# Patch embedding from turned planes without a DRAM round trip, merged with the attention's preparations

### Which function is being tuned?

```python
# x (32, 3, 96, 96), txt (32, 128, 256), W (768, 256), all f32
patches = lax.conv_general_dilated_patches(inputs, filter_shape=[16, 16], window_strides=[16, 16], ...)
patches = patches.reshape(B, -1, C * PATCH * PATCH)      # a plain reshape of (channel-and-pixel, patch) to (36, 768)
h = jnp.einsum('bnf,fh->bnh', patches, W)
h = jnp.concatenate([h, txt], axis=1)
h = h + attn(_layernorm(h, axis=-1), Wq, bq, Wk, bk, Wv, bv, Wo, bo)
h = h + ffn(_layernorm(h, axis=-1), ...)                 # 2 shared and 8 routed experts, top 2
```

### What does the change do?

- The DRAM tensor `patches` goes. A block of 128 columns of the reordered planes is turned on PE (96 planes in, 128 features out), six blocks to a patch row of all planes, twelve rows ("lines") in all. DVE and ACT copy half of each line into `turned`, whose columns are tokens in the order line, plane. Nine tiles of 128 such tokens are multiplied with W as soon as their lines are there.
- The token order now is line-major, so the store to `patch_h` is cut into 18 pieces, half of them issued by SP and half by ACT.
- The attention's preparations stand in the same stage: its weights, biases and text are loaded directly after W; weight maximum, scales, the turned weights and text statistics are worked on between the patch steps. `tok_w` and `w_in` lie in the space of `w1s`.
- Patch rows' statistics are taken from the nine product tiles, finished with two roots on POOL, and put as two more columns (`STAT` = 258) beside each row before it is stored; the load back, first of 4 images, then of 28, brings them along. The stage ends with the first load; POOL waits for the second in the attention.
- The fills of `e_p` and `zeros` move into the attention's beginning.

```diff
+    sb = lambda n, s, d=F32: ctx.enter_context(nc.sbuf_tensor(n, s, d))
+    T["h_text"] = sb("h_text", [P, NB, D])
+    T["h_patch"] = sb("h_patch", [NPATCH, NB, STAT])
...
+    T["xT"] = [sb(f"xT{i}", [P, 2, KD, SEQ + 2 * HALF], F16) for i in range(2)]
...
+def front(nc, x, W, txt, A, T, w1s):
+    PLANES = BATCH * CHANNELS
+    LINES = IMAGE * IMAGE // FLAT
+    TOK = PLANES * LINES
+    NT = TOK // P
+    KC = FLAT // P
+    HK = KC // 2
+    PIECES = 2
+    IN_PIECE = BATCH // PIECES
+    FIRST_BACK = 4
+    TURNED = {n: [t for t in range(NT) if -(-(t + 1) * P // PLANES) - 1 == n] for n in range(LINES)}
+    SEGMENTS = []
+    for n in range(LINES):
+        a = n * PLANES
+        while a < (n + 1) * PLANES:
+            z = min((n + 1) * PLANES, (a // P + 1) * P)
+            SEGMENTS.append((n, a, z))
+            a = z
...
+        ordered = sb("ordered", [PLANES, IMAGE * IMAGE])
+        arena = sb("front_arena", [P, KC * TOK + NT * STAT])
+        planes = arena[0:PLANES, 0:IMAGE * IMAGE]
+        turned = arena[:, 0:KC * TOK].rearrange("p (k t) -> p k t", k=KC)
+        h_rows = arena[:, KC * TOK:].rearrange("p (t d) -> p t d", d=STAT)
+        later = w1s[:].rearrange("p s n k c -> p (s n k c)").bitcast(F32)
+        tok_w = later[:, 0:KC * D].rearrange("p (k d) -> p k d", d=D)
+        w_in = later[:, KC * D:(KC + 4 * KD) * D].rearrange("p (n k d) -> p n k d", n=4, k=KD)
...
         dst = ordered[:].rearrange("p (i j y x) -> p y i j x", i=PATCH, j=PATCH, y=GRID)
+        def half_of(n, half):
+            cols = t_ps[half][:, 0:HK * PLANES].rearrange("p (k c) -> p k c", k=HK)
+            return turned[:, half * HK:(half + 1) * HK, n * PLANES:(n + 1) * PLANES], cols
         with nc.Block() as block:
...
             @block.sync
             def _(sp):
...
+                for n in range(GRID // 2):
+                    own = slice(2 * n * BAND, 2 * (n + 1) * BAND)
+                    sp.dma_start(planes[:, own], x_v[:, own]).then_inc(plane_in[n], 16)
+                sp.dma_start(tok_w, W.rearrange("(k p) d -> p k d", p=P)).then_inc(tok_in, 16)
                 for n, name in enumerate(("Wq", "Wk", "Wv", "Wo")):
...
+                    sp.dma_start(w_in[:, n], A[name].rearrange("(m p) c -> p m c", p=P)).then_inc(attn_in, 16)
                 with nc.allow_non_contiguous_dma(reason="256 biases onto partitions"):
                     for n, name in enumerate(("bq", "bk", "bv")):
...
+                        sp.dma_start(b_in[:, n], A[name].rearrange("(m p) -> p m", p=P)).then_inc(attn_in, 16)
+                sp.dma_start(bo[:], A["bo"].partition_broadcast(P)).then_inc(attn_in, 16)
+                for q in range(PIECES):
+                    own = slice(q * IN_PIECE, (q + 1) * IN_PIECE)
+                    sp.dma_start(text[:, own], txt[own].rearrange("b p d -> p b d")).then_inc(text_in[q], 16)
+                sp.wait_ge(S["stats_placed"], 1)
+                by_line = T["patch_h"].rearrange("(p n) d -> n p d", n=LINES)
+                for n, a, z in SEGMENTS[0::2]:
+                    sp.dma_start(by_line[n, a - n * PLANES:z - n * PLANES, :], h_rows[a % P:a % P + z - a, a // P, :]).then_inc(h_stored, 16)
+                sp.wait_ge(h_stored, 16 * len(SEGMENTS))
+                for n, own in enumerate((slice(0, FIRST_BACK), slice(FIRST_BACK, BATCH))):
+                    sp.dma_start(h_patch[:, own], T["patch_h"].rearrange("(b p) d -> p b d", p=NPATCH)[:, own]).then_inc(T["patch_back"][n], 16)
+                sp.wait_ge(T["patch_back"][0], 16)
...
             @block.gpsimd
             def _(g):
                 g.memset(text[:, BATCH:], 0.0)
...
+                g.memset(stats[:, BATCH:], 1.0)
+                g.memset(h_patch[:, BATCH:], 0.0)
...
+                g.wait_ge(S["bigs"], 1)
+                g.partition_all_reduce(big_all[:], big[:], P, bass.bass_isa.ReduceOp.max).then_inc(S["reduced"], 1)
+                g.wait_ge(S["eps_done"], 1)
+                g.tensor_tensor(rstd[:], rstd[:], expo[:], ALU.pow).then_inc(S["root_done"], 1)
+                g.wait_ge(S["eps_done"], 2)
+                g.tensor_tensor(p_rstd[:], p_rstd[:], expo[:, 0:NT], ALU.pow).then_inc(S["root_done"], 1)
...
             @block.vector
             def _(dve):
...
+                def copies(first, last):
+                    for n in range(first, last):
+                        dve.wait_ge(S["turned_v"], n + 1)
+                        to, cols = half_of(n, 0)
+                        dve.tensor_copy(to, cols).then_inc(S["copied_v"], 1)
+                def patches(first, last):
+                    for t in range(first, last):
+                        dve.wait_ge(S["copied"], t + 1)
+                        dve.bn_stats(p_stats[:, t, :], h_rows[:, t, 0:D]).then_inc(S["bn_done"], 1)
+                def texts(q):
+                    dve.wait_ge(text_in[q], 16)
+                    for b in range(q * IN_PIECE, (q + 1) * IN_PIECE):
+                        dve.bn_stats(stats[:, b, :], text[:, b, :]).then_inc(S["bn_done"], 1)
                 for n, y in enumerate(range(0, GRID, 2)):
...
+                    dve.wait_ge(plane_in[n], 16)
+                    dve.tensor_copy(dst[:, y], src[:, y]).then_inc(S["reordered_v"], 1)
+                copies(0, 4)
+                dve.wait_ge(attn_in, 16 * 8)
+                dve.tensor_reduce(big[:, 0:4], w_in.rearrange("p n k d -> p n (k d)"), AX, ALU.max, apply_absolute_value=True)
+                dve.tensor_reduce(big[:, 4:7], b_in[:], AX, ALU.max, apply_absolute_value=True).then_inc(S["bigs"], 1)
+                copies(4, 8)
+                patches(0, 3)
+                dve.wait_ge(S["reduced"], 1)
...
+                copies(8, LINES)
+                dve.wait_ge(S["consts_done"], 1)
+                for i in range(2):
+                    for n in range(2):
+                        dve.memset(T["v_p"][i][n * HALF:(n + 1) * HALF, HI, :, n, HD:VW], 1.0)
+                for q in range(PIECES - 1):
+                    texts(q)
+                for n in range(4):
+                    dve.wait_ge(S["w_high"], n + 1)
+                    flat = lambda part: w[:, n, part].rearrange("p k d -> p (k d)")
+                    dve.scalar_tensor_tensor(flat(LO), w_ps[n][:, :], w_scale[:, n:n + 1], flat(HI), ALU.mult, ALU.subtract).then_inc(S["w_low"], 1)
+                texts(PIECES - 1)
+                dve.wait_ge(S["bn_done"], 3 + BATCH)
+                moments_of(dve, stats[:], mean, rstd, gap, S["links"], 0)
+                dve.tensor_scalar(rstd[:], rstd[:], 1.0 / D, LN_EPS, ALU.mult, ALU.add).then_inc(S["eps_done"], 1)
+                patches(3, NT)
+                dve.wait_ge(S["bn_done"], NT + BATCH)
+                moments_of(dve, p_stats[:], p_mean, p_rstd, p_gap, S["links"], 3)
+                dve.tensor_copy(h_rows[:, :, D], p_mean[:])
...
             @block.scalar
             def _(act):
+                def copies(first, last):
+                    for n in range(first, last):
+                        act.wait_ge(S["turned_a"], n + 1)
+                        to, cols = half_of(n, 1)
+                        act.activation(to, cols, ACT.Copy).then_inc(S["copied_a"], 1)
+                        for t in TURNED[n - 1] if n else ():
+                            rows_out(t)
+                def rows_out(t):
+                    act.wait_ge(S["embedded"], t + 1)
+                    act.activation(h_rows[:, t, 0:D], h_ps[t % 2][:, 0:D], ACT.Copy).then_inc(S["copied"], 1)
                 for n, y in enumerate(range(1, GRID, 2)):
...
+                    act.wait_ge(plane_in[n], 16)
+                    act.activation(dst[:, y], src[:, y], ACT.Copy).then_inc(S["reordered_a"], 1)
+                copies(0, LINES)
+                for t in TURNED[LINES - 1]:
+                    rows_out(t)
+                act.wait_ge(S["chain"], 6)
+                for n in range(4):
+                    act.wait_ge(S["w_turned"], n + 1)
+                    act.activation(w[:, n, HI].rearrange("p k d -> p (k d)"), w_ps[n][:, :], ACT.Copy, scale=w_scale[:, n:n + 1]).then_inc(S["w_high"], 1)
+                act.wait_ge(S["stats_placed"], 1)
+                by_line = T["patch_h"].rearrange("(p n) d -> n p d", n=LINES)
+                for n, a, z in SEGMENTS[1::2]:
+                    act.dma_start(by_line[n, a - n * PLANES:z - n * PLANES, :], h_rows[a % P:a % P + z - a, a // P, :]).then_inc(h_stored, 16)
...
             @block.tensor
             def _(pe):
...
+                def turn(n):
+                    for half, (done, copied) in enumerate((("turned_v", "copied_v"), ("turned_a", "copied_a"))):
+                        if n:
+                            pe.wait_ge(S[copied], n)
+                        for k in range(HK):
+                            at = n * FLAT + (half * HK + k) * P
+                            mm = pe.transpose(t_ps[half][:, k * PLANES:(k + 1) * PLANES], ordered[:, at:at + P], T["ident"][0:PLANES, 0:PLANES])
```

(147 more changed lines are left out.)

151 lines of the change are left out of this document (27 added, 124 removed).

### Where does the old version spend its time?

How to read it: one execution, slowest core, us unless ns; L and a number is a source line. 1 busy time by engine, 2 the same in 40 slices (tenths; PEclk the granted TensorE clock), 3 DMA queues, 4 the chain that set the end, 5 groups by cost and what they waited for, 6 DMA issues and landing times.

```text
span 1891.2 us, 47222 instructions
## 1 busy us (share of the span) xinstructions
PE 1659.4 (88%) x16099; PEld 1386.9 (73%) x16163; DVE 1352.4 (72%) x2702; ACT 825.5 (44%) x1647; POOL 719.6 (38%) x656
## 2 busy tenths in 40 slices
PE   0718999999999999255899999999999999999997
PEld 0606676767767676155688888889888888888886
DVE  0458989898989898668677687756556556556686
ACT  2004555555555555333434376544344344344342
POOL 0067767777676766063565150000000000000476
PEclk9959999999999999555899999999999999999999
DMA  7631010000000010433676374321111111111465
GB/s 172 212 100 49 25 45 24 28 24 38 31 28 24 24 45 25 128 114 114 207 244 228 136 239 142 108 73 46 49 48 47 49 48 47 50 47 48 130 192 177
DMA packets 123598, 170.36 MB, mean 90 GB/s; under 512 B 11916, under 2 KB 107996, under 8 KB 123324
## 3 DMA queue, kind: packets, MB, share of 16 engines
q1 hardware_dynamic: 113708, 142.82, 23.5%
q0 software_dynamic: 9840, 26.88, 4.4%
HBM read 102.55 MB, written 67.11 MB: 90 GB/s over the span
## 4 chain that ended last, share of the span: by engine, by line
PE 46%; DVE 2%; issue 1%; POOL 1%; DMA 1%; ACT 0%; POOLq 0%; DVEq 0%; ACTq 0%
PE f_ps L1448 8%; PE f_ps L1449 8%; PE f_ps L1450 8%; PE f_y L1460 7%; PE f_y L1462 7%; PE f_y L1461 7%; PE f_t L1436 1%; POOL f_arena L1729 1%; DMA f_arena<-y_rows,slot 1%; DMA out_dram<-f_arena 0%; DVE f_hl L1585 0%; DVE w1r L1242 0%; DVE f_arena L1625 0%; DVE f_hh L1583 0%; DVE w2r L1242 0%
## 5 line engine op out<-in xcount | busy, mean ns | idle before, releaser
L620 POOL TENSOR_TENSOR kbd<-qk,head_of 128x1312 f16<-128x1312 f16 x130 | 305.6, 2371 | 121.5 <-DVE qk L670 121.5
L1729 POOL DMA_INDIRECT f_arena<-y_rows,slot x82 | 85.4, 1042 | 678.8 <-DMA y_rows<-f_out 650.3
L1535 ACT ACTIVATE f_hf<-f_ps,b1T_r,scale_r 128x256 f32<-128x256 f32 x384 | 195.7, 559 | 304.0 <-PE f_ps L1450 303.9
L1535 ACT ACTIVATE f_hf<-f_ps,b1T_s,scale_s 128x256 f32<-128x256 f32 (+1 forms) x336 | 169.1, 555 | 226.0 <-PE f_ps L1450 199.2
L1448 PE MATMUL f_ps<-f_xh,w1r 128*128 128x256 f16 x768 | 209.5, 273 | 1.3 <-issue 1.3
L1460 PE MATMUL f_y<-w2r,f_hh 128*128 x768 | 209.5, 273 | 0.0
L1450 PE MATMUL f_ps<-f_xh,w1r 128*128 128x256 f16 x768 | 209.5, 273 | 0.0
L1461 PE MATMUL f_y<-w2r,f_hh 128*128 x768 | 209.5, 273 | 0.0
L1462 PE MATMUL f_y<-w2r,f_hl 128*128 x768 | 209.5, 273 | 0.0
L1449 PE MATMUL f_ps<-f_xl,w1r 128*128 128x256 f16 x768 | 209.5, 273 | 0.0
L1460 PE MATMUL f_y<-w2s,f_hh 128*128 128x256 f16 x656 | 179.8, 274 | 4.1 <-DVE f_out L1606 4.1
(11 more groups left out here) (299 smaller groups left out, 3951.9 us busy)
## 6 DMA issues: line engine op xcount, KB each, us to landing
f_arena<-in_L_ffn_W_r_dram SPq DMA_DIRECT2D x64, 512.0 KB, 5.0
slot_rows<-attn_zeros SPq DMA_DIRECT2D x16, 784.0 KB, 3.3
f_rows<-slot_rows SPq DMA_DIRECT2D x48, 256.0 KB, 2.7
y_rows<-f_out SPq DMA_DIRECT2D x48, 256.0 KB
f_rows<-xn_rows SPq DMA_DIRECT2D x21, 256.0 KB, 5.0
xn_rows<-r_xn SPq DMA_DIRECT2D x41, 128.0 KB, 1.7
base_rows<-r_h SPq DMA_DIRECT2D x41, 128.0 KB, 1.7
f_sent<-xn_rows POOLq DMA_DIRECT2D x41, 128.0 KB, 4.0
```

The source lines that it names most:

```text
L620: last = g.tensor_tensor(kbd[q][:, part], qk[q][:, 1, part].unsqueeze(1).to_broadcast([P, HG, SEQ]), head_of[:].unsqueeze(2).to_broadcast( ...
L1535: last = act.activation(hf[p % 2][:, j2, 0:cols], pair[p][:, j2, 0:cols], ACT.Gelu, bias=bias_of(2 * p + j2), scale=scale[:, 1:2])
L1729: g.indirect_dma_start(y[q][:, b], None, T["y"][:, :], bass.IndirectOffsetOnAxis(ap=T["slot"][:, which, t:t + 1], axis=0), bounds_check=NT ...
```

### What were the times without the change?

| what | us |
|---|---|
| median of 3 runs (1888.55 to 1891.96) | 1890.81 |
| the profiled execution, its own time | 1893.03 |
| its span | 1891.2 |
| PE / DVE / ACT / POOL busy | 1659.4 / 1352.4 / 825.5 / 719.6 |
| span from 0 to 40 us: PE / DVE / ACT busy | 0.00 / 4.55 / 9.66 |
| span from 40 to 90 us: PE / DVE / ACT busy | 32.00 / 18.34 / 3.45 |
| span from 90 to 130 us: PE / DVE / ACT / POOL busy | 3.65 / 27.64 / 2.42 / 22.45 |
| fill of `attn_zeros` on POOL (preparations) | 1.39 |
| fill of `e_p` on POOL (preparations), each of two | 0.94 |
| issue of one bias's load on SP's queue | 0.71 |
| bn_stats of one 256-wide row set on DVE, mean | about 0.33 (34 in 11.20) |

### Faster or slower?

Run time went down by 1.7%.

The kernel after takes 1857.89 us (median of 4 runs, 1857.21 to 1858.47) against 1891.13 us before (median of 4, 1888.55 to 1891.96): ratio 0.9826, 95% interval 0.9809 to 0.9843, so 33.2 us faster. The forecast was 1873 us, between 1863 and 1883.

What follows compares the result with a forecast made beforehand. Before the loop no engine was taken as saturated; a chain set its start at 130.4 us. 130.4 - 112 - 1.5 = 17 us go, taken as 18: 1873 us, 8 in 10 between 1863 and 1883.

Steps and rivals of the forecast that it cites:

- The trip: Before the attention loop: planes in order at 30.6 us, PE working at 54.7; 24 us through DRAM, afterwards start at 30.7.
- The issue gap: POOL before its first root: 7 us of issue assumed to recur after the wait; with the 5.9 us root, 98.
- PE's patch phase: PE from 30.7 us: products 24, transposes at most 9, weights 2, slow start and copy waits 6; ends near 71.
- The statistics' overlap: DVE behind its last copy: text statistics 10.6 us, weights' low parts 3, moments 1.5; done at about 85.
- Stores and load back: Stage's end: nine store issues per queue at 0.7 us, landing 3, load back of 4 images about 3.5; about 112.
- The fills in the loop: The attention loop's first steps pay about 1.5 us for the fill of zeros.
- The rival to the other side: Loop: 258-wide rows lengthen POOL's normalisation, 0.7 us more per image of 32, 22 us, for 1895 us; slower given 0.04.

### Why the prediction had the direction and missed the size

**Main cause of the outcome.** The kernel went from 1891.1 to 1857.9 us because the attention loop starts 36.9 us earlier (93.5 instead of 130.4 us). About 20 of the 33.2 us go with the planes' trip through DRAM: with the direct turning alone, and preparations and patch statistics in a second stage as before, the kernel took 1870.7 us, 20.5 less than before. Its first stage ended 20.8 us earlier (71.4 instead of 92.2), and its second was 2.8 shorter (35.4 instead of 38.2), since the fills of `zeros` and `e_p`, 3.3 us, stayed in the attention; what those fills alone are worth wasn't measured. The other 12.8 us are the shorter tail between the patches and the loop, which merging the stages and carrying the statistics with the rows give together. That PE's first operand is on the path in full was shown by putting a trip back into the kernel after, with the loads of the kernel before: PE started 28.4 us later, and the kernel took 29.6 us more.

**What failed.** The forecast had the loop start at 113.5 us, with 1.5 charged for fills in the loop, and it was 93.5. The direction and the trip were right; four terms of the sum were too large: the idle time before POOL's first root (7.0 us, and wrong in its mechanism: the wait hid it), the patch phase on PE (6.1 with its start), DVE's work behind that phase (3.7), and stores, load back and fills (3.2).

**The trip: right.** The forecast had PE start at 30.7 us and called 24 us the trip; PE started at 29.7, 25.0 earlier than before, 24.1 of them the trip (30.6 to 54.7) and the rest planes that were in order about 1 us sooner.

**The issue gap: 7.0 us assumed, 0.1 found.** A root is POOL's tensor_tensor that raises the rows' variances to the power -1/2. The forecast let 7 us of idle time, which stood before POOL's first root in the kernel before, recur behind the wait for the text's moments ("I let it recur after the wait: 98"), though it named the case that it doesn't. It didn't: the root began at 75.30, 0.1 us after DVE's last write. The gap belongs to POOL's going on from the all-reduce to a tensor_tensor, and here it passed inside the 34 us that POOL waited for a semaphore. With another all-reduce put directly before the root 6.89 us were back, the loop started 7.8 later, and the kernel took 6.5 more. The Trainium skill, "GPSIMD Engine Reference", section 2.1 on instruction dispatch, says that the first call to a freshly loaded kernel pays a load of about 6 us with no visible instruction. These traces agree in kind, with 6.9 to 7.2 us between an all-reduce and a root; that it can hide under a wait is what the runs here add. But it isn't paid at a first call alone: with the preparations in a stage of their own, behind both roots, about 7.5 us came again after the all-reduce. That the gap is such a load is taken from that page, not shown.

**PE's patch phase: mis-sized by 5 us.** Products, transposes and the weights' turns were put at 24, 9 and 2 us, with 6 more for slow first microseconds and waits for copies: PE was to end near 71. The phase took 35.2 us (29.7 to 64.9) instead of the 40.3 between 30.7 and 71, as much as the first three terms add up to. With a start 1.0 us earlier, PE ended 6.1 us before the forecast.

**The statistics' overlap: mis-sized by 3.7 us more.** The forecast let DVE's text statistics, low parts and moments (15.1 us) run from the last copy to 85, 14 us behind PE's end. They took 15.2 us, from the last copy at 59.98 to 75.20, but the last copy ends 4.9 us before PE does, since two tiles' products run behind it: they were over 10.3 us behind PE's end.

**Stores and load back: mis-sized by 1.7 us.** From the placed statistics to the loop the forecast went from 100 to 112 (its three terms add up to 12.8); it was 10.3 (83.19 to 93.49). The nine issues of a queue, put at 0.7 us each from a bias's load, take 4.69 us on SP and 5.07 on ACT instead of 6.3. The load back is issued 1.7 us after the last of them, at 89.97, where 3 were allowed, and takes the 3.5 us of the forecast.

**The fills in the loop: 1.5 us charged, none paid.** From its first normalisation to POOL's first instruction of the router the loop takes 644.7 us after and 645.3 before.

**Sum.** The forecast's loop start, 112 with 1.5 for the fills, is 20.0 us later than 93.5: 6.1 from PE's start and phase, 3.7 from the overlap, 7.0 from the gap, 1.7 from stores and load back, and 1.5 charged for the fills. No one of them alone takes the forecast to what was measured. Of the 36.9 us 33.2 are seen in the medians. Through loop and router the lead is kept (the experts' first row load is at 866.0 instead of 903.4, 37.4 earlier); the experts' stage then takes 989.8 instead of 987.8 us, which leaves 35.4; and the profiled execution of before was 1.9 us above its median. Why the experts' stage is 2 us longer stays open: it took 989.2 to 991.1 us in the profiles of all six edits of the kernel after too, those with a trip put back and those with the preparations apart among them, so neither the trip nor the merging is the reason.

**What the reading of the tail before missed.** The forecast took it for load back, statistics, fills and a root, one behind the other. It was two chains side by side: the load back with its statistics, and POOL's own program from 92.2 to 130.1 us, with 8.1 and 7.0 us of gaps, two roots and 10.1 us of fills and selects. With only the preparations put apart again the kernel took 20.0 us more; with only the statistics taken after the load back 9.7 more; with both 12.8, less than the preparations alone, since load back and statistics then ran beside POOL's chain (83.5 to 94.0 us the patch statistics, 79.8 to 106.0 POOL's chain) instead of ahead of it. What undoing a part costs is not its share of the gain. Whether carrying the statistics alone would have gained anything in the kernel before wasn't tried.

**The rival to the other side,** a slower loop by 0.7 us an image from the wider rows: not seen, as the loop's 644.7 us show.

### What carries over to other kernels?

Read a serial stage as chains, one engine at a time, and add up "issue" gaps and fills of the engine that nobody looks at: here POOL's program was as long as the whole stage. A gap between two kinds of instructions of one engine moves with the change: ask whether the engine will have a wait there to hide it. When work is put behind a phase of another engine, count from its own last task in that phase, not from the phase's end.

### What did the runs show of the hardware?

- POOL goes on from an all-reduce to fills and selects without a gap (94.83 to 95.11 us with the preparations apart), but idles for 6.9 to 7.2 us before a root on tensor_tensor (7.02, 6.89 and 7.21 in three kernels). With the preparations apart, fills, selects and a stage boundary stood between the all-reduce and the next tensor_tensor, the loop's first normalisation: it began 10.8 us after POOL's last select and 7.5 us after DVE, the last at work in that stage. So the gap was hidden in the kernel after, in a semaphore wait of 34 us inside a stage, and not in the 3 us or so that POOL idled before that boundary.
- DVE's tensor_scalar stood until a row of POOL's fills was over: 5.85 us in the kernel before, where the same instruction without fills beside it took 0.18; 3.71 us with the direct turning alone; and with the preparations apart two such instructions of 2 values a partition 4.8 us each, up to 100.28 us, where POOL's last fill ended at 100.26. A scalar_tensor_tensor beside the first fill took 0.16. The Trainium skill, "SBUF — State Buffer", section "Who interferes with whom", says that a DVE instruction in a two-port mode and POOL shut each other out for whole instructions; the traces agree, and for a row of 8 to 13 fills, not only for one; that the tensor_scalar ran in such a mode no run shows.

```profile
95.26 0.16 DVE L296 SCALAR_TENSOR_TENSOR attn_big_all<-attn_big_all 128x3 f32<-128x3 f32 x1 [3.81 <-POOL attn_big_all L256]
95.46 4.82 DVE L297 TENSOR_SCALAR attn_big_all<-attn_big_all 128x2 f32<-128x2 f32 x1
```

- The reordered planes, read back from DRAM in two parts, landed 20.4 us after issue (median) with a plane of 36 KB to each of 96 partitions, and 10.2 us (the larger part) with 3 KB rows over 128 partitions, text loads queued behind in both; PE started 11.6 us apart.
